# A four-layer attention and feed-forward kernel: layer 2 reordered by need, its routing rows made by quarters, and layer 3's first tokens turned elsewhere

**Profiler page.** One profiled execution on the slowest core, in us unless ns is written; L12 is line 12 of the kernel. 1 busy time (PEld: TensorE's weight loads), 2 busy tenths in 40 slices (PEclk: granted clock), 3 DMA queues, 4 the chain that ended last, 5 costly groups with the idle time before them and its releaser, 6 DMA issues. The chain is left out here.

```text
span 959.5 us, 16203 instructions
## 1 busy us (share of the span) xinstructions
PE 894.6 (93%) x4834; PEld 686.2 (72%) x4834; DVE 704.8 (73%) x1629; ACT 519.1 (54%) x993; POOL 584.4 (61%) x562
## 2 busy tenths in 40 slices
PE   7897998999898888999999999999999989998887
PEld 5555775666597846788888888888887667666765
DVE  6897776999656789866666666666667568887866
ACT  3455566455562165566666666666666444444365
POOL 6511444577701354777777777777777678887600
PEclk9999999999999999999999999999999899999798
DMA  6000000322000000200000000000000100000001
GB/s 195 1 2 1 1 1 1 94 66 66 28 1 28 2 0 24 104 26 21 24 25 25 25 22 25 25 25 25 25 20 1 44 1 1 0 1 1 1 12 33
DMA packets 27287, 24.45 MB, mean 25 GB/s; under 512 B 3467, under 2 KB 24163, under 8 KB 26979
## 3 DMA queue, kind: packets, MB, share of 16 engines
q1 hardware_dynamic: 27235, 23.80, 8.1%
HBM read 22.74 MB, written 1.05 MB: 25 GB/s over the span
## 5 line engine op out<-in xcount | busy, mean ns | idle before, releaser
L1836 PE MATMUL psum<-xw 128*128 128x512 f32 x1248 | 324.8, 396 | 4.6 <-DVE xw L1477 2.6
L690 POOL TENSOR_TENSOR hh<-arena,hh 128x512 fp32r<-128x512 f32 x176 | 228.2, 1297 | 81.0 <-ACT hh L856 79.3
L1836 PEld LDWEIGHTS psum<-xw 128*128 128x128 f32 x1248 | 233.5, 189 | 57.8 <-issue 7.2
L1673 DVE TENSOR_TENSOR psum<-psum,arena 128x512 f32<-128x512 f32 x176 | 123.0, 699 | 100.3 <-PE psum L1836 91.3
L856 ACT ACTIVATE hh<-arena 128x512 fp32r<-128x512 f32 x228 | 142.2, 625 | 49.2 <-DVE arena L1767 45.2
L1086 ACT ACTIVATE arena<-psum 128x512 f32<-128x512 f32 x176 | 105.4, 599 | 116.5 <-PE psum L1836 116.4
L1836 PE MATMUL psum<-hh,wdn 128*128 128x512 f32 x528 | 148.5, 390 | 0.2 <-POOL hh L690 0.2
L1678 DVE TENSOR_TENSOR arena<-psum,arena 128x512 f32<-128x512 f32 x176 | 121.7, 692 | 8.9 <-DVE psum L1673 2.9
L1836 PEld LDWEIGHTS psum<-hh,wdn 128*128 128x128 f32 x528 | 98.9, 188 | 21.0 <-POOL hh L690 0.5
L1836 PE MATMUL psum<-arena 128*32 128x128 f32 (+6 forms) x992 | 90.7, 318 | 10.8 <-ACT arena L856 5.1
L856 ACT ACTIVATE arena<-psum 128x512 f32<-128x512 f32 (+7 forms) x82 | 56.0, 691 | 57.3 <-PE psum L1836 25.3
(11 more groups left out here) (291 smaller groups left out, 1542.1 us busy)
## 6 DMA issues: line engine op xcount, KB each, us to landing
egu<-in_w SPq DMA_DIRECT2D x44, 128.0 KB, 2.0
egu<-in_egu SPq DMA_DIRECT2D x16, 256.0 KB, 2.6
edn<-in_w SPq DMA_DIRECT2D x44, 64.0 KB, 1.8
edn<-in_edn SPq DMA_DIRECT2D x16, 128.0 KB, 2.1
arena<-in_w SPq DMA_DIRECT2D x1, 1536.0 KB, 6.9
X<-in_x SPq DMA_DIRECT2D x4, 256.0 KB, 5.3
arena<-in_ctxTd SPq DMA_DIRECT2D x2, 512.0 KB, 5.9
arena<-in_conv SPq DMA_DIRECT2D x1, 1024.0 KB, 4.7
```

The costliest lines, as they stand in the source:

```text
L690: pool.tensor_tensor(hh[:, s % 4, 1, :], h1[:, s % 2, :], hh[:, s % 4, 0, :].bitcast(F32), ALU.subtract).then_inc(hh_lo, 1)
L1673: dve.tensor_tensor(bank(2 + k), bank(2 + k), sil[:, k, :], ALU.mult).then_inc(prod_done, 1)
L1836: return pe.matmul(dst, lhsT=lhsT, rhs=rhs, start=start, stop=stop)
```

**Starting point.**

- time, median of 3 runs: 960.87 us (960.47 to 960.97)
- time of the profiled execution: 961.18 us
- its span: 959.5 us
- granted TensorE clock, mean: 0.972
- PE / PEld busy: 894.6 us (93%) / 686.2 us (72%)
- DVE busy: 704.8 us (73%)
- ACT busy: 519.1 us (54%)
- POOL busy: 584.4 us (61%)

**Computes.**

```python
x = x + xattn1(_layernorm(x), ctx)
x = x + ffn1(_layernorm(x))                  # 64 experts; its loop is the longest stage
x = x + xattn2(_layernorm(x), ctx, ctx)      # layer 2
x = x + ffn2(_layernorm(x))
x = x + xattn3(ctx, ctx, _layernorm(x))      # layer 3
x = x + ffn3(_layernorm(x))

def xattn2(query, key_, value):
    Q, K, V = query @ Wq.T + bq, key_ @ Wk.T + bk, value @ Wv.T + bv
    return softmax(Q @ K.T / sqrt(128)) @ V

def ffn2(x):                                 # 8 experts, widths 4 x 128 and 4 x 256
    probs = sigmoid(x @ router_w.T)
    topw, sel = top_k(probs, 2)
    combine = topw / topw.sum()              # one weight per token and expert
    h = square(relu(x @ W1))                 # per expert
    return sum_e(combine[e] * (h[e] @ W2[e]))

def ffn3(x):
    h = silu(conv3(bit_linear(x, w1)) + conv_b)   # w1 rounded to -1, 0, 1; conv3 is depthwise
    return bit_linear(h, w2)
```

**Patch.** In layer 2's attention the value products, the second query bias and the exponentials are issued in another order, and the transposed pairs' copies are split off from the exponentials. Some groups are normalised by ScalarE (`applied_by_act`), from a negative scaled mean that GpSimd makes. The router's rows are handed over one quarter at a time, most by ScalarE, where the loop waited for all eight; `down2` follows four units behind `up2`, not three. The products of layer 3's weights with its convolution (`layer3_weights`) move from GpSimd ahead of the loop to VectorE in the last iteration of layer 1's loop; their input is loaded early in that loop, and `w2all` and `ctx_twice` are loaded behind it. Layer 3's first tokens are transposed into banks 4 to 7, its query biases are issued before its transposes, and most of the `busy` matmuls are gone.

```diff
         def applied_behind(L, g):
-            return (L == 0 and g > 0) or (L in (1, 5) and g < NG - 1) or (L in (4, 6) and g != 2)
+            return (L == 0 and g > 0) or (L == 1 and g < NG - 1) or (L == 5 and g < 2) or (L in (4, 6) and g in (1, 3))
+        def applied_by_act(L, g):
+            return (L in (4, 6) and g == 0) or (L == 5 and g == 2)
-        LN_BANKS = {..., 6: (0, 1, 2, 3)}
+        LN_BANKS = {..., 6: (4, 5, 6, 7)}
@@ SyncE (loads)
+            load_pair(0)
             sp.wait_ge(hid_done, 1)
+            sp.dma_start(convB, A["conv"][0:3].partition_broadcast(P)).then_inc(conv_in, 16)
+            sp.dma_start(conv_bias, A["conv"][3].partition_broadcast(P)).then_inc(conv_in, 16)
+            with sp.Fori(1, NC1 // 2 - 1) as i:
+                load_pair(i)
             sp.dma_start(w2all, A["w2"]).then_inc(w2_in, 16)
             sp.dma_start(ctx_twice.rearrange("p b j -> p (b j)"), A["ctxTd"]).then_inc(ctx_in, 16)
-            with sp.Fori(0, NC1 // 2 - 1) as i:
...
-            sp.dma_start(convB, A["conv"].partition_broadcast(P)).then_inc(w2_in, 16)
@@ GpSimd
+                if applied_by_act(L, g):
+                    then(pool.tensor_tensor(rstd[:, s], veps[:, s], neghalf[:, s], ALU.pow))
+                    pool.tensor_tensor(veps[:, s], stats[:, s, 0], rstd[:, s], ALU.mult).then_inc(ln_rstd, 1)
+                    return
...
                     w2_low(1)
-                    layer3_weights()
                     experts2_low()
@@ ScalarE
+            def normalise(L, g):
...
+                for t in range(4 * g, 4 * g + 4):
+                    last = act.activation(xn[:, t, :], X[:, t, :], ACT.Identity, scale=rstd[:, t:t + 1], bias=veps[:, t:t + 1])
...
+            normalise(4, 0)
             ...
             ln_evac_group(4, 0)
+            ln_evac_group(4, 1)
+            load_table(ACT.Exp)
+            ln_evac_group(4, 2)
+            exponentials(0, 0)
+            values_evac(v2, 0, 1, 5)
+            pairs_evac(0, 0)
+            ln_evac_group(4, 3)
             w2_high(0) to w2_high(3)
+            exponentials(0, 1)
+            values_evac(v2, 1, 2, 4)
+            pairs_evac(0, 1)
...
+            for k in range(1, NG):
+                row2(k)
+            for q in range(NG):
+                row2(NG + q)
+                hidden2_high(q)
@@ VectorE
             for s in range(4 * RG):
                 hidden1(UNITS1 - 4 * RG + s, s)
+                if s % 2 == 0 and 2 <= s < 10:
+                    layer3_weights(s // 2 - 1)
...
-            for k in range(4):
-                dve.wait_ge(rb_mm, NG * RG + 2 * k + 2)
-                dve.tensor_copy(cB[:, k // 2, 1024 * (k % 2) + 512:1024 * (k % 2) + 1024], bank(5 + 2 * (k % 2))).then_inc(rb_sb[1], 1)
-            for k in range(2):
-                dve.wait_ge(rb_sb[k], 2 * RG + 4)
+            dve.wait_ge(rb_mm, NG * RG + 1)
+            dve.tensor_copy(cB[:, 0, 0:512], bank(4)).then_inc(rb_sb[1], 1)
@@ TensorE, layer 2's attention
             mm(bank(4), wk2[:, :], ctxT[:, :]).then_inc(qk2_mm, 1)
-            busy(7, 3)
+            values_row(5, "v2_b")
             ln_transpose(4, 0)
...
             ln_transpose(4, 1)
-            pe.wait_ge(ctx_in, 32)
-            values(0, 6, wv2, "v2_b")
             pe.wait_ge(qk2_sb, 2)
             scores(0, 4, 0, kq2)
-            query_bias(0, 1, k2T)
             ln_transpose(4, 2)
-            values(1, 7, wv2, "v2_b")
+            pe.wait_ge(ctx_in, 32)
+            values(0, 5, wv2)
+            ln_transpose(4, 3)
+            pairs_T(0, 0)
             pe.wait_ge(v2_sb, 1)
-            pairs_T(0, 0)
-            ln_transpose(4, 3)
             for t in range(4):
                 attend(0, 4, t, v2)
+            query_bias(0, 1, k2T)
             scores(0, 4, 1, kq2)
...
@@ TensorE, layer 2's loop
-                busy(6, 6)
...
-                for q in range(2):
-                    pe.wait_ge(rb_sb[q], 2 * RG + 4)
-                busy(7, 12)
...
-            for n in range(UNITS2 + 3):
+            for n in range(UNITS2 + NG):
                 if n < UNITS2:
                     up2(n)
                 if n == 3:
                     combine_rows2()
-                if n >= 3:
-                    down2(n - 3)
+                if n >= NG:
+                    down2(n - NG)
@@ TensorE, layer 3's attention (before, ln_transpose(6, g) began with 15, 7, 3 and 3 busy matmuls)
+            pe.wait_ge(x_done, 5 * NT + 4)
+            query_bias(1, 0, k3T)
+            busy(4, 3)
             ln_transpose(6, 0)
+            pe.wait_ge(x_done, 5 * NT + 8)
+            query_bias(1, 1, k3T)
             ln_transpose(6, 1)
-            pe.wait_ge(ln_xnT, NG * 6 + 2)
-            query_bias(1, 0, k3T)
             scores(1, 6, 0, kq3)
-            query_bias(1, 1, k3T)
             ln_transpose(6, 2)
+            pe.wait_ge(x_done, 5 * NT + NT)
+            busy(3, 5)
+            ln_transpose(6, 3)
             pe.wait_ge(ln_xnT, NG * 6 + 3)
             pairs_T(1, 0)
-            ln_transpose(6, 3)
```

More of the change, by code:

```diff
@@ L275, in build_program @@
         giT = carve(2, 2 * NC3, P, dt=BF16)
-        taken[0] = 21600
+        taken[0] = 24096
         sel2 = carve(2, P, dt=BF16)
         w2q = carve(NC3, D, dt=BF16)
-        convB = carve(4, HID3)
-        taken[0] = 20000
+        taken[0] = 8192
+        convB = carve(3, HID3)
+        taken[0] = 10464
         w3f = carve(3, HID3)
+        taken[0] = 19432
+        conv_bias = carve(HID3)
         taken[0] = 12000
@@ L577, in _, with load_pair @@
                 load_dn(k, k, 0)
+            def load_pair(i):
+                for k in range(2):
+                    load_gu(i * 2 + (k + 2), k, i * 2 + (k + 1))
+                    load_dn(i * 2 + (k + 2), k, i * 2 + (k + 1))
+            load_pair(0)
             sp.wait_ge(hid_done, 1)
+            sp.dma_start(convB, A["conv"][0:3].partition_broadcast(P)).then_inc(conv_in, 16)
+            sp.dma_start(conv_bias, A["conv"][3].partition_broadcast(P)).then_inc(conv_in, 16)
+            with sp.Fori(1, NC1 // 2 - 1) as i:
+                load_pair(i)
             sp.dma_start(w2all, A["w2"]).then_inc(w2_in, 16)
@@ L1136, in _ @@
                 copy(oT[:, 512 * q:512 * q + 512], bank(4 + q)).then_inc(o1_done, 1)
+            def normalise(L, g):
+                act.wait_ge(ln_rstd, NG * L + g + 1)
+                if g:
+                    act.wait_ge(ln_xn, NG * L + g)
+                for t in range(4 * g, 4 * g + 4):
+                    last = act.activation(xn[:, t, :], X[:, t, :], ACT.Identity, scale=rstd[:, t:t + 1], bias=veps[:, t:t + 1])
+                last.then_inc(ln_xn, 1)
             def exponentials(n, hf):
@@ L1141, in exponentials, with pairs_evac, values_evac @@
                 act.activation(e2[:, 8 * hf:8 * hf + 8, :], s2[:, 8 * hf:8 * hf + 8, :], ACT.Exp, scale=float(D) ** -0.5).then_inc(sim_exp, 1)
+            def pairs_evac(n, hf):
                 act.wait_ge(e2_tp, 2 * n + hf + 1)
                 copy(e2T[:, 512 * hf:512 * hf + 512], bank(PAIRS_T[n] + hf)).then_inc(e2_sb, 1)
+            def values_evac(to, hf, count, k):
+                act.wait_ge(v2_mm, count)
+                copy(to[:, B // 2 * hf:B // 2 * (hf + 1), :].rearrange("p b d -> p (b d)"), bank(k)).then_inc(v2_sb, 1)
             def w2_high(part):
@@ L1155, in _ @@
             act.wait_ge(qk2_mm, 2)
-            copy(kq2, bank(5)).then_inc(qk2_sb, 1)
+            copy(kq2, bank(6)).then_inc(qk2_sb, 1)
+            ln_evac_group(4, 1)
[5 more added lines that the diff above has]
+            ln_evac_group(4, 3)
             act.wait_ge(w2_in, 16)
@@ L1160, in _ @@
             w2_high(0)
-            ln_evac_group(4, 1)
             w2_high(1).then_inc(wgu_hi, 1)
-            act.wait_ge(v2_mm, 1)
-            copy(v2[:, 0:B // 2, :].rearrange("p b d -> p (b d)"), bank(6)).then_inc(v2_sb, 1)
-            ln_evac_group(4, 2)
             w2_high(2)
[L1167 to L1170, removed]
             w2_high(3).then_inc(wgu_hi, 1)
+            exponentials(0, 1)
+            values_evac(v2, 1, 2, 4)
+            pairs_evac(0, 1)
+            load_table(ACT.Sigmoid)
             act.wait_ge(qk2_mm, 3)
-            copy(k3T, bank(4)).then_inc(qk2_sb, 1)
-            exponentials(0, 1)
-            load_table(ACT.Sigmoid)
+            copy(k3T, bank(6)).then_inc(qk2_sb, 1)
             act.wait_ge(qk2_mm, 4)
@@ L1182, in _, with tokens5 @@
             copy(kq3, bank(4)).then_inc(qk2_sb, 1)
[L1183 to L1187, removed]
+            def tokens5(g):
                 r = slice(512 * g, 512 * g + 512)
@@ L1190, in _, with tokens5_high, routed2 @@
                 copy(xnT[:, r], bank(LN_BANKS[5][g])).then_inc(ln_xnT, 1)
+            def tokens5_high(g):
                 copy(norm_half(g, 0), bank(LN_BANKS[5][g])).then_inc(xh_hi, 1)
[L1192 to L1195, removed]
+            def routed2(hf):
+                act.wait_ge(rl_mm, 3 + hf)
```

(79 more changed lines are left out.)

79 lines of the change are left out of this document (39 added, 40 removed).

**Predicted.** Outside the loops it took no engine as full: a chain of handovers, layer 2's loop included, sets the time. Gains of 5 + 2 + 3.5 + 5 + 2 = 17.5 us, less 0.5, gave 944 us, 8 in 10 between 935 and 953.

**Effect.** Faster: a run takes 1.5% less time than it did.

The changed kernel takes 946.83 us (945.96 to 948.67) against 960.92 us (960.47 to 962.34): a ratio of 0.9848, with a 95% interval of 0.9823 to 0.9872, so 14 us less. The profiled execution took 946.55 us, its span was 944.8 us.

The account below looks back on a forecast made before the run.

Parts of the forecast that it names:

- The loop: Layer 2's loop: down four units behind up opens GpSimd's closing round; 0.11 us for each of 48 units, 5 us.
- Layer 2's attention: Score and exponential waits: about 5 of 7.6 us back; last group's norm, one group moved to ScalarE: about 2 us.
- Rows by quarters: Ahead of layer 2's loop: first unit needs one row only; with layer 3's weights off GpSimd's path, about 3.5 us.
- The other half of this term: GpSimd's 3.72 us and a conversion on layer 3's weights, before its first low part, leave the path; within the 3.5 us.
- Layer 3: Layer 3's waits of 1.46 and 1.75 us ahead of the softmax and its denominators shrink by about 2 us.
- The costs: Four added VectorE operations of about 0.7 us each in layer 1's loop, seven row copies by ScalarE: 0 to 1 us.
- The rival, a lower clock without fillers: TensorE's clock falls for some 15 units, each 1.4 us longer, ending at 965 us; slower had chance 0.05.

**Why the prediction was right, and where it was off.**

The prediction said 944 us between 935 and 953; the kernel takes 946.8 us. The range and the direction held, and so did the mechanism of the loop and of the attentions' waits. That the sum came out within 3 us is in part luck. Between the first output of layer 2's attention and its loop it foretold a gain of 5.5 us, and the trace shows a loss of 3.7, 9.2 us off; the other terms came out 7 us better than it said, and the two errors nearly met.

**The main cause.** Three chains of handovers got shorter: by the lengths of the stages, the start of layer 2's attention gave 7.25 us (21.94 to 14.69), its loop 5.5 us (75.33 to 69.79) and layer 3's first tokens 4.0 us (18.62 to 14.66). Layer 1's end came 1.9 us earlier, and 3.7 us were lost ahead of layer 2's loop. By the rows and the undoings, what shortened them is the order of the work, the engine that does it and, in layer 3, perhaps the fillers that are gone. A part of the first gain is the clock: the first scores took 1.96 us at its upper level where they had taken 3.51 at the lower. Each chain was undone by itself: with down three units behind up the kernel took 953.3 us, with layer 3's first tokens as before 952.9 us, with most of layer 2's first half of attention as before 956.1 us. By their ratios to the kernel before, these cost 6.4, 5.7 and 8.9 us, 21 us together and more than the 14 us of the whole change. The undoings aren't exact, and the last one gave back only 2.25 of the 7.25 us at the attention's first output and lost most of the rest behind it, under a lower clock. They show that each part counts, and aren't shares of a sum.

**The loop: right, 5 us foretold, 5.5 measured.** The prediction took GpSimd's idle 0.45 us after each three low parts as a round that closes because down follows three units behind up. With four, a unit takes 1.44 us and not 1.54, 5 us for 48 units; with three again, all else as changed, 1.54 us is back (4.63 us for three). The limit that it named for afterwards, GpSimd's own 1.39 us, isn't reached: `hidden2` has two buffers and waits for GpSimd to have read the one of two units ago, and the rows show this wait once in every two units, which take 2.87 us. No run changed the buffers.

**Layer 2's attention: the first half right, the second missed.** The prediction counted on 5 us from the waits for scores (4.59 us) and exponentials (3.03 us), and 2 us from the last group's norm, where GpSimd was behind. The two waits fell to 0.43 and 0.70 us, 6.5 us together. A further wait of 0.98 us, VectorE's for GpSimd ahead of the group that it normalises itself, disappeared; the sum didn't have it. With most of the first half as before this wait was back at 0.98 us. But the wait ahead of the last norm only went from 2.96 to 2.60 us and changed its owner: ScalarE, at 1.65 us for a group behind copies in its own program, now releases it. And the router's second selection starts 22.77 us after the first output of the attention, where it was 19.16. This loss of 3.6 us is nearly all of the 3.7 ahead of the loop. By the rows, 0.7 us of it had come by the last norm, another 1.0 by the third group's transposes, which waited 1.37 us for a copy that ScalarE makes behind its normalisation, and 1.9 behind them, where the router's last 16 matmuls took 3.42 us at the lower clock and not 1.91. With 17 filler matmuls ahead of the third and fourth groups' transposes they took 1.91 again, but the fillers cost as much. No run gave this group back to GpSimd, so these shares are read, not tested.

**Rows by quarters: 3.5 us foretold, none measured.** This is the step that failed. The weights' way from VectorE's last cast to the first weighted unit took 5.8 us before (783.75 to 789.56) and 5.9 us after (778.26 to 784.16). The prediction looked at GpSimd, VectorE and the copies, and not at what TensorE has ahead of the weights' transposes. The change put the second half of layer 3's value products behind the router, and TensorE did 11.8 us of work without a pause, of it 4.15 us for these products, 1.9 for fillers and 3.24 for the first ups, while finished weights waited 3.2 us. With the products left out, VectorE's wait for the transposes fell from 3.87 to 0.71 us, this stage by 3.2 us and the weights' way to 2.7 us: the quarters save 3.1 us of the 5.8, near what was foretold, once TensorE is free. The time of that kernel, 946.2 us, didn't show it, as its part ahead of the change ran 2.4 us longer in the trace. The lower clock has a part in the lateness that stays open. With the 17 fillers the granted clock between 769 and 778 us rose from 0.50 to 0.92 and the router's and the value products' matmuls got 3.3 us shorter, but the fillers and slower ups took most of it back: the stage gained 0.8 us and the time nothing (946.7 us).

The other half of this term was misread. GpSimd's 3.72 us and a conversion on layer 3's weights hardly stood in the way before: its first low part started at 792.50, and ScalarE's copy, which that part reads, ended only at 792.11. So this work held it back by 0.4 us at most. The row of ScalarE in the kernel before:

```profile
791.48 0.63 ACT L856 ACTIVATE hh<-arena 128x512 fp32r<-128x512 f32 x1 [2.52 <-DVE arena L1767]
```

**Layer 3: 2 us foretold, 4.0 measured.** The waits ahead of softmax and denominators (1.46 and 1.75 us) fell by 2.1 us together, as said. The rest the sum left out: VectorE's wait of 0.97 us for GpSimd ahead of its own group is gone, an operation of 0.69 us on a bias, about 0.8 us with its gap, moved from ahead of the softmax to behind the first outputs, and the wait ahead of these outputs fell by 0.1 us. With layer 3's first tokens as before, the wait of 0.97 us was back.

**The loads: not in the sum, about 1.4 us.** Before, two loads of 2 MB together for later layers were issued right ahead of the next 128 KB of expert weights, and ScalarE waited 3.54 us for these; behind the loop they brought no such wait. With the large loads put back, a wait of 3.80 us returned and the stretch of the loop grew from 356.9 to 358.5 us.

**The costs: right.** Four more operations of VectorE in layer 1's last iteration were to cost 0 to 1 us. With the loads put back but these operations kept, that stretch takes 358.50 us against 358.24 before, so about 0.3 us, one execution of each. ScalarE's seven rows delayed nothing: GpSimd's first low parts in the loop come in pairs with 0.33 us between them, as later in it.

**The rival, a lower clock without fillers.** It was to last for some 15 units of the loop and to end at 965 us. The lower level came, but not where it was feared: from 769 to 779 us, for the router's last matmuls, the moved products and the fillers, and again from 786 to 789 us, for the first units of the loop; from 790 us the clock was at 1.00. In the second stretch three matmuls up took 1.65 us and three down 1.48, against 0.85 each later, so 1.4 us more for a unit, as foretold, but for hardly more than one. Before, the first half's scores of layer 2 were at the lower level, and in the changed kernel they are at the upper: low stretches moved rather than grew, and the mean over the span is 0.970 against 0.972.

**What to carry to other kernels.**

Where a loop repeats a short idle time after every k units, follow the round that closes there: with one more unit between producer and consumer it either opens or shows the next buffer that closes it, here two halves of `h2`. When work is moved off one engine's path, read the programs of all engines up to the handover: the matmuls that were moved out of one wait stood in front of the next, and ate a gain of 3 us elsewhere. Large loads for later belong behind the small ones for which somebody already waits.

**What the runs showed of the hardware.**

A short delay can go together with a larger loss through the granted clock. In the kernel with most of layer 2's first half of attention as before, the first output of the attention came 2.25 us later. Its clock fell from 1.00 to 0.50 near 752 us, a mean of 0.59 between 750 and 760 us where the changed kernel has 1.00. The same scores, outputs and value products took 8.90 us and not 4.88, and the loop began 7 us later. That the delay itself made the clock fall is not shown: the order of the work differs too.

A busy TensorE didn't keep its clock. In the kernel with 17 more fillers its records show it busy without a gap from 760 to 778 us, and yet the granted clock fell at about 776.6 us: eight records of 128 x 128 fillers from 776.60 took 1.87 us, where ten at 771.08 had taken 1.36 us. Right before the fall it had done the router's products of eight columns, a row product from one partition and value products of 128 x 128. What made the clock fall no run here shows. The Trainium skill, in TensorE: Matmul & The Clock Gate, section What's actually happening, has the gate follow how busy the engine has been lately, between levels of 1.2 and 2.4 GHz. The two levels are the ones in this trace, but the fall after 16 us without an idle time isn't explained by the busy time that a profile shows, and the measurement decides.

The same code ahead of the change reached layer 1's loop anywhere from 377.66 to 381.30 us, in stretches where the granted clock differed as well (0.89 to 1.00 in the first 30 us). An effect of 1 to 3 us is better read from the length of its stage than from the time of the kernel.
